# Layer 3: the node table's store moves from a stage of its own into the edge stage

### What is the reference?

```python
x0, x1 = _lin_irreps(x0, x1, W_up0, W_up1)      # node features, projected: the node table
h = edge_feats
for W in (W_mlp1, W_mlp2, W_mlp3):              # a small network for each edge
    h = SILU_2MOM * silu(h @ W / sqrt(W.shape[0]))
w1, w2, w3, w4 = split(h @ W_mlp4 / sqrt(W_mlp4.shape[0]), 4, axis=-1)
s0, s1 = x0[sender], x1[sender]                 # a fetch of one table row for each edge
p1, p2 = w1 * s0 * y0, (w2 * s0)[:, :, None] * y1[:, None, :]
p3, p4 = w3[:, :, None] * s1 * y0[:, None, :], w4 * einsum('eum,em->eu', s1, y1) / SQRT3
msg0 = segment_sum(concatenate([p1, p4], -1), receiver)
msg1 = segment_sum(concatenate([p2, p3], 1), receiver)
o0, o1 = _lin_irreps(msg0, msg1, W_out0, W_out1)
```

### Which lines change?

The stage `g3_table` is gone. The edge stage has a SyncE stream that issues the same transfer first, and GpSimd's stream waits for its landing ahead of the first fetch. No other stream waits for it.

```diff
-def edges_stage(core, w, table, sums, rows, W1, W_raw, loads):
+def edges_stage(core, w, table, up, sums, rows, W1, W_raw, loads):
...
+        stored = st.sem("table_stored")
+
+        @st.block.sync
+        def _(sp):
+            sp.dma_start(table.rearrange("(i p) d -> p i d", p=P), up).then_inc(stored, 16)
+
         @st.block.gpsimd
         def _(pool):
+            pool.wait_ge(stored, 16)
             for g in range(groups):
...
-        with Stage(core, "g3_table") as st:
-            stored = st.sem("table_stored")
-
-            @st.block.sync
-            def _(sp):
-                sp.dma_start(table.rearrange("(i p) d -> p i d", p=P), up).then_inc(stored, 16)
-                sp.wait_ge(stored, 16)
-        edges_stage(core, w, table, sums, edge_rows, W1, W_raw, mlp_loads)
+        edges_stage(core, w, table, up, sums, edge_rows, W1, W_raw, mlp_loads)
```

### What does the profiler show before the change?

One profiled execution on the slowest core, in us unless ns is written; L12 is line 12 of the kernel. 1 busy time (PEld: TensorE's weight loads), 2 busy tenths in 40 slices (PEclk: granted clock), 3 DMA queues, 4 the chain that ended last, 5 costly groups with the idle time before them and its releaser, 6 DMA issues. The chain is left out here.

```text
span 3218.1 us, 32733 instructions
## 1 busy us (share of the span) xinstructions
PE 2687.1 (84%) x11412; PEld 1930.2 (60%) x11412; DVE 1832.5 (57%) x2922; ACT 1218.2 (38%) x2001; POOL 709.3 (22%) x445
## 2 busy tenths in 40 slices
PE   8897769999669987889997999984859999986723
PEld 3433348889358863567886777743647777753412
DVE  7554463342657752259985544343157676744598
ACT  0123242221448861147884333110136666620211
POOL 2435000000025550026663000001023333301000
PEclk9898989999979998889998999985979999987966
DMA  5200100000169972069995221013642332220100
GB/s 194 89 3 5 40 1 0 0 0 1 41 236 378 385 276 95 4 242 355 386 387 197 67 66 66 1 69 131 213 119 79 84 84 81 79 95 0 43 4 10
DMA packets 113274, 370.65 MB, mean 115 GB/s; under 512 B 14448, under 2 KB 28656, under 8 KB 87920
## 3 DMA queue, kind: packets, MB, share of 16 engines
q1 hardware_dynamic: 94000, 318.51, 26.7%
q0 software_dynamic: 19136, 50.35, 5.6%
HBM read 334.08 MB, written 34.73 MB: 115 GB/s over the span
## 5 line engine op out<-in xcount | busy, mean ns | idle before, releaser
L161 PE MATMUL banks<-pool 128*128 128x256 f32 (+3 forms) x1984 | 562.7, 443 | 37.3 <-PEq L147 21.5
L161 PEld LDWEIGHTS banks<-pool 128*128 128x128 f32 (+1 forms) x1984 | 367.9, 192 | 204.4 <-issue 151.3
L1726 DVE TENSOR_TENSOR f_experts_low<-f_raw,f_experts_high 128x2048 fp32r<-128x2048 f32 x128 | 371.7, 2941 | 80.6 <-ACT f_experts_high L1670 80.6
L1670 ACT CAST f_experts_high<-f_raw 128x2048 fp32r<-128x2048 f32 x192 | 366.7, 1915 | 108.4 <-PE banks L172 94.4
L1580 POOL TENSOR_TENSOR f_experts_low<-f_raw,f_experts_high 128x2048 fp32r<-128x2048 f32 x64 | 328.2, 5130 | 273.7 <-ACT f_experts_high L1670 273.6
L170 PE MATMUL banks<-f_experts_high,f_experts_x_high 128*128 128x512 f32 x544 | 218.7, 402 | 8.6 <-DVE f_experts_low L1726 7.2
L172 PE MATMUL banks<-f_experts_high,f_experts_x_low 128*128 128x512 f32 x544 | 215.4, 396 | 0.0
L171 PE MATMUL banks<-f_experts_low,f_experts_x_high 128*128 128x512 f32 x544 | 214.5, 394 | 0.0
L2522 PEld LDWEIGHTS banks<-g3e_messages,g3e_weighted_one_hots 128*128 128x128 f32 x840 | 159.5, 190 | 81.5 <-issue 67.1
L2522 PE MATMUL banks<-g3e_messages,g3e_weighted_one_hots 128*128 128x256 f32 x840 | 204.1, 379 | 0.0
L2563 ACT ACTIVATE g3e_weighted_one_hots<-g3e_one_hots,g_edge_rows 128x128 f32<-128x128 f32 x560 | 174.9, 389 | 5.8 <-DVE g3e_one_hots L2588 5.7
(11 more groups left out here) (517 smaller groups left out, 5120.7 us busy)
## 6 DMA issues: line engine op xcount, KB each, us to landing
f_raw<-in_f_pieces SPq DMA_DIRECT2D x192, 1024.0 KB, 7.4
pool<-in_f_W SPq DMA_DIRECT2D x32, 512.0 KB, 7.1
pool<-in_m_Wqkv SPq DMA_DIRECT2D x9, 1024.0 KB, 8.1
slot_rows<-xnT SPq DMA_DIRECT2D x2, 3840.0 KB, 19.8
branches<-slot_rows SPq DMA_DIRECT2D x30, 256.0 KB, 7.8
expert_rows<-branches SPq DMA_DIRECT2D x30, 256.0 KB, 8.0
slot_rows<-xnT SPq DMA_DIRECT2D x1, 4096.0 KB, 29.2
f_rows_in<-slot_rows SPq DMA_DIRECT2D x16, 256.0 KB, 5.1
```

Of the source, the lines that this page charges most:

```text
L161: last = nc.tensor.matmul(out, left, right, start=(j == 0), stop=(j == n - 1))
L1670: nc.scalar.copy(flat(high[n % RING][:]), raw[n % RAW][:]).then_inc(high_ready, 1)
L1726: nc.vector.tensor_tensor(flat(low[n % RING][:]), raw[n % RAW][:], flat(high[n % RING][:]).bitcast(F32), ALU.subtract).then_inc(split, 1)
```

### What were the times without the change?

| | us |
|---|---|
| median of 3 runs | 3223.65 |
| lowest and highest | 3216.94, 3224.99 |
| the profiled execution's own time | 3219.79 |
| its span in the trace | 3218.1 |

### What was predicted before the run?

The prediction took the path to be serial around the store, and TensorE's work to fix the edge stage's length later. VectorE's start 5.4 us earlier passes to the end: 3223.65 minus 5.4 is 3218.2 us; predicted 3218, range 3210 to 3224.

### What happened to the run time?

The kernel needs nearly the same time, 0.16% less.

| | before | after |
|---|---|---|
| median of 22 runs, us | 3222.52 | 3215.74 |
| lowest and highest, us | 3215.57, 3225.82 | 3210.13, 3224.30 |
| the profiled execution's own time, us | 3219.79 | 3213.62 |
| its span, us | 3218.1 | 3211.9 |

After over before, estimated from all these runs, is 0.9984, with a 95% interval of 0.9978 to 0.9990: 5.2 us faster, between 3.2 and 7.1 (the ratio's distance from 1 times 3222.52). The two medians alone lie 6.8 us apart, inside that interval.

A forecast was written before the change was run, and what follows sets the result against it.

The forecast's parts named there:

- The fixed part and the moved part: Before the edge stage: one change of stage and the store's landing leave the path; fetches still wait, gaining under a microsecond.
- The size: At the edge stage's opening: VectorE starts about 5.4 us earlier, when the store was issued, 0.28 us after the last tile.
- The number: Whole kernel: 3223.65 minus 5.4 is 3218.2 us, predicted as 3218 us.
- The loads that VectorE waits for: At the edge stage's opening: edge rows take 5.5 us to land, issued some 10 us before the store; no obstacle.
- The fetches' slack: Early edge stage: first fetch near 2368, first message about 2385, some 17 us later, so the fetches are not short.
- The passage to the end: Edge stage, 2420 to 2840: TensorE is busy all the time, so the earlier start passes through to the end.
- The hope that TensorE would begin at the higher clock: TensorE's first edge-stage matmul: with a gap about half as long it may start above 0.50, adding a few us of gain.
- The way to slower: Edge stage: clock's rise some 20 us later against shifted work, costing about 10 us, ending near 3228; slower by over 0.3%: 0.05.

### Why the prediction came out right

The main cause of the gain: the store's landing in DRAM no longer stands between two stages. In the kernel before, all engines waited out the 4.3 us of a 1 MB store that GpSimd's fetches alone have to wait for, and VectorE, whose preparation opens the edge stage, sat idle for 5.67 us. With the change it sits idle for 0.97. With the landing put back in front of VectorE, the separate stage still gone, it was 4.66; with the separate stage kept and only its wait gone, 1.75. So 3.92 us of the 4.70 come without removing the stage, and taking the stage away adds the last 0.78. The kernel became 5.2 us faster (3.2 to 7.1), 0.16%.

- The fixed part and the moved part. The prediction took one change of stage and the landing off the path of the engines that open the edge stage, and left the landing on GpSimd's path alone. That is what the trace shows: the first fetch came 4.80 us after the last projected tile, where it had been 5.69, and no message waited for it.
- The size. It forecast 5.4 us, by letting VectorE begin when SyncE could issue, 0.28 us after the last projected tile. VectorE needed 0.97, so the term is 4.70 us. This is the step that was mis-sized, by 0.7 us. The prediction's own terms gave less than 5.4: two changes of stage in 5.67 less 4.3 are 0.7 each, and one of them with the landing makes 5.0. What fills VectorE's 0.97 us was not tried. It can pass while VectorE waits: with the wait for the store put at the head of its edge stage, VectorE began about 0.1 us behind the landing (0.28 to the issue, 4.3 to the landing, 4.66 in all).
- The number. 3218 us was taken from a median of three runs, 3223.65; over 22 runs it is 3222.52, and that less 4.7 is 3217.8. The measured median, 3215.74, is another 2 us lower, still inside the interval of the gain (3.2 to 7.1). The range, 3210 to 3224, also holds the median of the kernel before, so that the time fell inside it says little for the mechanism. The traces and the experiments carry that.
- The loads that VectorE waits for were no obstacle, as forecast: the edge rows landed 5.8 us after an issue at 2352.88, well before 2364.00.
- The fetches' slack. With the first fetch made to wait until 10.6 us after the last projected tile, 5.8 us later than in the changed kernel, the first message came at the same place, 22.68 us after the last tile.
- The passage to the end. With the store's stage five times in a row, VectorE's start moved by 18.6 us and the span by 17.8. An offset ahead of this stage, in which TensorE is busy all the time, arrives at the end, as nearly as these traces show it: the stretches that no kernel changes differ by up to 4 us.
- The hope that TensorE would begin at the higher clock failed. The gap before its first matmul fell from 10.32 to 5.56 us, but the granted clock had gone to 0.50 at about 2364.7, some 3 us before that matmul.
- The way to slower, a clock that rises 20 us late, did not happen. A weaker form of it did in other kernels: in the three with the landing put back, the stage kept or the fetches late, the clock rose 5 to 6 us behind the first message instead of 0.5 us ahead of it, and the first five messages took 1.4 to 1.7 us more. Against before, the profiled changed kernel had luck there: 0.85 us between the first message and the next stage, of which 0.40 at the clock's rise. Its 6.2 us shorter span is the change's 4.7, this 0.85 and 0.65 in the other stretches.

The store's 4.3 us also agrees with an estimate from the Trainium skill, "DMA: Bandwidth & Descriptors", section "Anatomy of one DMA — SWDGE (gpsimd) path". Its fit of 2.0 us plus the bytes at 436 GB/s gives 4.4 us for 1 MB; the fit is for transfers that GpSimd issues, and this one was issued by SyncE.

### What carries over to other kernels?

Where a stage ends on a transfer's landing, ask which engine reads what it writes; move the wait to that engine alone, and the landing goes under the other engines' work if the reader has slack. Price the move by the idle time of the engine that opens the next stage, less that engine's own time to enter a stage where nothing is waited for, not the time of the queue that happens to issue first. Where one program's runs lie 14 us apart, a gain of 5 us is proved by cutting the trace at events around the change, and by multiplying the cost until the time shows it.

### What was not expected of the hardware?

TensorE's clock rose at different places in almost equal work. After the projection the granted clock fell from 1.00 to 0.50 (2.4 to 1.2 GHz) while TensorE was idle, about 5 us after its last matmul in before and 2.4 us after it in after: the last matmuls ended at 2362.45 and 2362.30, and the windows below, of before and then of after, put the falls at 2367.5 and 2364.7 (the clock is the third column from the end).

```profile
2367.00:2368.00 1.00, 0.00 (x0) 0.00 (x0) 0.00 (x0) 0.00 (x0) 0.00 (x0) 0.76 0.13 45
```

```profile
2364.00:2365.00 1.00, 0.00 (x0) 0.00 (x0) 0.96 (x5) 0.00 (x0) 0.00 (x0) 0.86 0.80 301
```

With the fetches made to wait, which leaves TensorE's gap at 5.56 us, it fell 5.3 us after the last matmul (2362.77), at 2368.0, only 0.3 us ahead of the next one at 2368.34:

```profile
2368.00:2369.00 1.00, 0.45 (x1) 0.18 (x1) 0.20 (x2) 0.12 (x1) 0.00 (x0) 0.51 0.00 0
```

In the other three kernels it fell 2.1 us after. So with the same gap the first matmul missed the higher clock by 3 us in one trace and by 0.3 in another.

The clock rose again between 0.5 us ahead of the first message and 5.7 us behind it, though TensorE's instructions up to there were the same. The Trainium skill, "TensorE: Matmul & The Clock Gate", section "What's actually happening", lets the place of the rise vary by half a microsecond. For this kernel, whose matmuls before the rise stand up to 1.9 us apart, the traces decide, and they show 6 us between kernels, which goes with up to 1.7 us of time.
